# Routing weights of a gated expert phase: built by token and spread by DMA, or masked by name and spread by TensorE

### What is the reference?

```python
h = jax.nn.relu(jnp.einsum('edi,bsi->bsed', proj_in, x))       # E = 8, d = 256, i = 128
o = jnp.einsum('eid,bsed->bsei', proj_out, h)
onehot = jax.nn.one_hot(ensembles, E, dtype=x.dtype)           # ensembles: (64, 64, 64) integers 0..7
gate = jnp.einsum('bks,bkse->bse', weights, onehot)            # weights: ctx_512, (64, 64, 64)
return jnp.einsum('bsei,bse->bsi', o, gate)
```

### What does the change do?

Names and context of one chunk are loaded together, names on 64 partitions and context on the other 64. Four transposes (`turnN`) put tokens on partitions; GpSimd compares the names with `e` and multiplies by the context, 256 elements each, for eight experts at steps 4 to 12 of the chunk before; one VectorE reduction at step 13 sums the 64 products of each token and expert; four transposes at step 15 (`gateT`) turn the sums to 8 x 512; they are stored to device memory and read back, each row by one DMA to all 128 partitions, into four slots of `WB`. The spreading matmuls, VectorE's comparisons, the split of the context and ScalarE's copies of `WB` are gone. Phase 2 fetches only the first chunk's names and context instead of all.

```diff
-            def equal(self, dve, e, c):
-                ...
-                dve.tensor_scalar(self.same[:, e % 2, :], names, float(e), None, ALU.is_equal).then_inc(self.s_same, 1)
-            def mask(self, pool, e, c, q, WBK):
-                ...
-                pool.tensor_tensor(self.masked[:, e % 4, :], self.same[:, e % 2, :], raw(self.chl[:, q, :]),
-                                   ALU.mult).then_inc(self.s_mask, 1)
+            def load(self, sp, c):
+                self.N.wait_read(sp, 2 * c - 2)
+                sp.dma_start(names_i.rearrange("k (b s) -> k b s", s=S), names_of(c)).then_inc(s_names, 16)
+                sp.dma_start(names_ctx[S:P, :].rearrange("k (b s) -> k b s", s=S), context_of(c)).then_inc(s_names, 16)
+
+            def product(self, pool, e, c):
                 if e == 0:
+                    self.N.wait_read(pool, 2 * c)
+                    ...
+                if e < E1:
+                    pool.tensor_scalar(self.prod[:, e, :, :], self.nt[:, :, 0:S], float(e), None, ALU.is_equal).then_inc(self.s_same, 1)
+                if e:
+                    pool.wait_ge(self.s_same, E1 * c + e)
+                    pool.tensor_tensor(self.prod[:, e - 1, :, :], self.prod[:, e - 1, :, :], self.nt[:, :, S:2 * S],
+                                       ALU.mult).then_inc(self.s_prod, 1)
+
+            def sums(self, dve, c):
+                dve.wait_ge(self.s_prod, E1 * c + E1)
+                ...
+                dve.tensor_reduce(self.w[:, :, :].rearrange("p t e -> p e t"), self.prod[:, :, :, :], AX.X,
+                                  ALU.add).then_inc(self.s_sum, 1)
+
+            def spread(self, sp, c, q, s_weighted):
+                self.N.wait_read(sp, 2 * c + 1)
+                sp.dma_start(self.mem[q, :, :], self.wT[q][:, :]).then_inc(self.s_begun, 16)
+                sp.wait_ge(self.s_begun, 16 * (c + 1))
+                sp.sem_inc(self.s_stored, 1)
+                for e in range(E1):
+                    n = c * E1 + e - self.SLOTS
+                    if not (isinstance(n, int) and n < 0):
+                        sp.wait_ge(s_weighted, n + 1)
+                    sp.dma_start(self.WB[:, e % self.SLOTS, :],
+                                 self.mem[q, e:e + 1, :].to_broadcast([P, CW])).then_inc(self.s_wb[e % self.SLOTS], 16)
...
                         do("up", v, c, q)
-                        if v % PER == 0 and (v + PER < NU or not last):
-                            do("mask", *((v // PER + 1, c, q) if v + PER < NU else (0, c + 1, 1 - q)))
-                    if (v - LAG) % PER == 0 and goes(v - LAG):
-                        u, k, r = before(v - LAG)
-                        do("spread", u // PER, k, r)
+                        if first and v == 1:
+                            do("sums", 0, 0, 0)
+                        if first and v == 2:
+                            do("gateT", 1, 0, 0)
+                        if not last and v == 3:
+                            do("turnN", 2 * c + 2, c + 1, 1 - q)
+                        if not last and 4 <= v <= 4 + E1:
+                            do("product", v - 4, c + 1, 1 - q)
+                        if not last and v == 13:
+                            do("sums", 0, c + 1, 1 - q)
                     if goes(v - 1):
                         do("low", *before(v - 1))
...
+                        if v == 15:
+                            do("gateT", 2 * c + 3, c + 1, 1 - q)
...
-                            pe.matmul(WBK.bank(0)[:, :], gates.ones[:, :], gates.masked[:, v % 4, :],
-                                      start=True, stop=True).then_inc(WBK.full, 1)
+                        elif stage == "turnN":
+                            ...
+                            for j in range(CT):
+                                ins = pe.transpose(N.bank(0)[:, j * P:(j + 1) * P], names_ctx[:, j * P:(j + 1) * P], ident[:, :])
+                            ins.then_inc(N.full, 1)
+                        elif stage == "gateT":
+                            pe.wait_ge(gates.s_sum, c + 1)
+                            N.wait_free(pe, v)
+                            for j in range(CT):
+                                ins = pe.transpose(N.bank(0)[0:E1, j * P:(j + 1) * P], gates.w[:, j, :], ident[:, :])
+                            ins.then_inc(N.full, 1)
```

More of the change, by code:

```diff
@@ L851, in _, with glu_phase @@
                         me.wait()
-        def glu_phase(st, items, rows, W1H, W1L, W2H, W2L, W3H, W3L, gates, early, fetches, names, weights):
+        def glu_phase(st, items, rows, W1H, W1L, W2H, W2L, W3H, W3L, gates, early, fetches):
             NU, NS, SLOTS, HD, LAG = NU0, ER + RU, 7, 3, 3
@@ L861, in glu_phase @@
                      16: "weigh", 19: "weightsT"}
-            FETCH, CONTEXT = (7, 10, 13), (9, 12)
+            FETCH = (7, 10, 13, 9, 12)
             LAST = {1: ("t_abs", 0), 2: ("t_abs", 1), 3: ("t_abs", 2), 6: ("t_sum", 0), 9: ("t_scale", 0),
@@ L966, in spread @@
                                 fetch(FETCH.index(s))
[L967 to L970, removed]
                     spread(0, 0)
@@ L1269, in mask @@
-            def mask(self, pool, e, c, q, WBK):
-                n = c * E1 + e
-                if e == 0:
[L1272 to L1275, removed]
-                pool.tensor_tensor(self.masked[:, e % 4, :], self.same[:, e % 2, :], raw(self.chl[:, q, :]),
-                                   ALU.mult).then_inc(self.s_mask, 1)
+                self.nt = sb(st, "nt", [P, CT, 2 * S])
@@ new lines, in __init__ @@
+                self.prod = sb(st, "prod", [P, E1, CT, S])
+                self.w = sb(st, "w_expert", [P, CT, E1])
+                self.wT = [sb(st, f"wT3{q}", [E1, CW]) for q in range(2)]
+                self.SLOTS = 4
+                self.WB = sb(st, "WB3", [P, self.SLOTS, CW])
+                self.mem = nc.dram_tensor("wmem3", [2, E1, CW], fp32, kind="Internal")
+                self.N = Ring(bank[7:8], sem(st, "n_full3"), sem(st, "n_free3"))
+                self.s_real, self.s_prod, self.s_sum, self.s_begun, self.s_stored, self.s_room, self.s_same = (
+                    sem(st, n) for n in ("names_real", "products3", "weights_summed", "store_begun3",
+                                         "weights_stored3", "products_room", "names_equal"))
@@ new lines, in __init__ @@
+                self.s_wb = [sem(st, f"wb3_landed{k}") for k in range(self.SLOTS)]
+            def load(self, sp, c):
[3 more added lines that the diff above has]
+            def product(self, pool, e, c):
+                if e == 0:
+                    self.N.wait_read(pool, 2 * c)
+                    pool.sem_inc(self.s_room, 1)
+                    if not (isinstance(c, int) and c == 0):
+                        pool.wait_ge(self.s_sum, c)
+                        pool.sem_inc(self.s_room, 1)
+                if e < E1:
[4 more added lines that the diff above has]
+                                       ALU.mult).then_inc(self.s_prod, 1)
@@ new lines, in sums @@
+            def sums(self, dve, c):
+                dve.wait_ge(self.s_prod, E1 * c + E1)
+                if not (isinstance(c, int) and c == 0):
+                    self.N.wait_read(dve, 2 * c - 1)
+                dve.tensor_reduce(self.w[:, :, :].rearrange("p t e -> p e t"), self.prod[:, :, :, :], AX.X,
[11 more added lines that the diff above has]
+                                 self.mem[q, e:e + 1, :].to_broadcast([P, CW])).then_inc(self.s_wb[e % self.SLOTS], 16)
@@ L1280, in kernel_program @@
         q_n = [sb(top, "wgate_n", [P, I1 // P, D]), sb(top, "wup_n", [P, I1 // P, D]), sb(top, "wdown_n", [D, I1])]
         WQ, mean_w = [sb(top, n, [P, 4, P], bf16) for n in ("WQg", "WQu", "WQd")], sb(top, "mean_w", [P, 3])
-        later = [nat[:, 0:TILES * BPT * S].bitcast(int32).rearrange("p (b s) -> p b s", s=S),
-                 nat[:, TILES * BPT * S:2 * TILES * BPT * S].rearrange("p (b s) -> p b s", s=S)]
+        names_i = nat[0:S, 0:CW].bitcast(int32)
+        names_ctx = nat[:, CW:2 * CW]
@@ L1286, in kernel_program, with names_of, context_of @@
+        def names_of(c):
+            return itok.rearrange("b k s -> k b s")[:, bass.ds(c * CT * BPT, CT * BPT), :]
+        def context_of(c):
+            return ctx_in.rearrange("b k s -> k b s")[:, bass.ds(c * CT * BPT, CT * BPT), :]
         if phases >= 2:
@@ L1308, in kernel_program @@
                            (q_n[1][:, :, :], w_up.rearrange("(k p) i -> p k i", p=P), s_w1),
-                           (q_n[2][:, :], w_down, s_w1)]
-                glu_phase(st2, items, rows, W1H, W1L, W2H, W2L, W3H, W3L, gates, early, fetches, *later)
+                           (q_n[2][:, :], w_down, s_w1),
+                           (names_i.rearrange("k (b s) -> k b s", s=S), names_of(0), s_names),
+                           (names_ctx[S:P, :].rearrange("k (b s) -> k b s", s=S), context_of(0), s_names)]
+                glu_phase(st2, items, rows, W1H, W1L, W2H, W2L, W3H, W3L, gates, early, fetches)
```

(66 more changed lines are left out.)

### What did one profiled run look like?

How to read it: one execution, slowest core, us unless ns; L and a number is a source line. 1 busy time by engine, 2 the same in 40 slices (tenths; PEclk the granted TensorE clock), 3 DMA queues, 4 the chain that set the end, 5 groups by cost and what they waited for, 6 DMA issues and landing times. The chain is left out here.

```text
span 1121.9 us, 20700 instructions
## 1 busy us (share of the span) xinstructions
PE 1025.9 (91%) x6281; PEld 808.8 (72%) x6287; DVE 836.5 (75%) x1751; ACT 578.6 (52%) x1079; POOL 599.2 (53%) x530
## 2 busy tenths in 40 slices
PE   3799999999998799999999999999979999997665
PEld 3577777777777587878778787878858888885333
DVE  4566776776767557767776767677779999998897
ACT  2343343343343456556565556565545555554686
POOL 3541540550440146565656565655639999997442
PEclk8899999999999999999999999999989999999699
DMA  5550000000000223122222222223100000000001
GB/s 144 136 147 8 15 16 7 14 16 7 14 7 1 67 72 108 57 96 66 86 74 85 73 83 69 89 62 103 49 1 1 1 0 0 0 0 1 11 28 38
DMA packets 72422, 51.89 MB, mean 46 GB/s; under 512 B 38404, under 2 KB 57094, under 8 KB 72374
## 3 DMA queue, kind: packets, MB, share of 16 engines
q1 hardware_dynamic: 71110, 50.45, 15.7%
q10 hardware_dynamic: 1264, 0.85, 0.3%
HBM read 49.04 MB, written 2.24 MB: 46 GB/s over the span
## 5 line engine op out<-in xcount | busy, mean ns | idle before, releaser
L1091 POOL TENSOR_TENSOR act<-act,WB 128x512 f32<-128x512 f32 (+1 forms) x176 | 227.4, 1294 | 183.2 <-ACT act L1053 183.1
L1124 DVE TENSOR_TENSOR HL<-bank,HH 128x512 fp32r<-128x512 f32 x192 | 132.6, 691 | 105.3 <-ACT HH L1058 102.0
L1058 ACT CAST HH<-bank 128x512 fp32r<-128x512 f32 x192 | 112.7, 587 | 110.1 <-DVE bank L1120 102.6
L762 POOL TENSOR_TENSOR QB<-QH,one 128x512 bf16<-128x512 f32 x64 | 65.0, 1043 | 183.3 <-ACT QH L709 183.2
L1053 ACT ACTIVATE act<-bank 128x512 f32<-128x512 f32 x192 | 115.4, 601 | 63.5 <-PE bank L994 57.9
L1120 DVE TENSOR_TENSOR bank<-bank,act 128x512 f32<-128x512 f32 x192 | 132.8, 691 | 10.8 <-POOL act L1091 7.6
L1492 ACT ACTIVATE HH<-bank 128x512 fp32r<-128x512 f32 x128 | 76.8, 600 | 79.4 <-PE bank L1445 78.4
L1276 POOL TENSOR_TENSOR masked<-same,chl 128x512 fp32r<-128x512 f32 x64 | 84.3, 1318 | 17.0 <-DVE same L1267 17.0
L1546 DVE SCALAR_TENSOR_TENSOR HL<-bank,HH 128x512 fp32r<-128x512 f32 x128 | 83.4, 679 | 2.2 <-ACT HH L1492 2.1
L632 PE MATMUL bank<-st_v,PT 128*64 128x130 f32 x1024 | 74.0, 281 | 8.8 <-DVE On L825 6.8
L1525 POOL TENSOR_TENSOR acc<-acc,part 128x512 f32<-128x512 f32 x56 | 78.8, 1407 | 6.0 <-DVE part L1554 5.7
(11 more groups left out here) (251 smaller groups left out, 2595.0 us busy)
## 6 DMA issues: line engine op xcount, KB each, us to landing
WB<-wmem SPq DMA_DIRECT2D x64, 256.0 KB, 3.2
WB<-wmem SPq DMA_DIRECT2D x32, 170.0 KB
X<-in_x SPq DMA_DIRECT2D x4, 512.0 KB, 9.7
st_t<-in_ctx SPq DMA_DIRECT2D x16, 128.0 KB, 2.7
st_v<-in_ctx SPq DMA_DIRECT2D x64, 32.0 KB, 2.2
nat<-in_L_ffn_W SPq DMA_DIRECT2D x4, 512.0 KB
nat<-in_itok_BxS2xS SPq DMA_DIRECT2D x16, 128.0 KB, 3.5
nat<-in_ctx SPq DMA_DIRECT2D x16, 128.0 KB, 6.3
```

The costliest lines, as they stand in the source:

```text
L1058: act.copy(HH[0:m, v % HD, :], U2.bank(v)[0:m, :]).then_inc(s_hi, 1)
L1091: pool.tensor_tensor(act1[0:m, v % HD, :], act1[0:m, v % HD, :], WB[0:m, s % SLOTS, :], ALU.mult).then_inc(s_gated, 1)
L1124: dve.tensor_tensor(HL[0:m, v % HD, :], U2.bank(v)[0:m, :], raw(HH[0:m, v % HD, :]), ALU.subtract).then_inc(U2.free, 1)
```

### How long did it take before?

| what | value |
|---|---|
| time, median of three (all) | 1124.56 us (1124.26 to 1127.13) |
| the profiled execution: its own time; its span | 1123.63 us; 1121.9 us |
| busy over the span: PE, DVE, ACT, POOL | 91%, 75%, 52%, 53% |
| phase 3's spreading matmuls, first and last start | 834.1 us, 1030.0 us |
| busy between 900 and 920 us (20 us): PE, DVE, ACT, POOL | 20.00, 18.69, 11.69, 18.15 us |
| granted TensorE clock, 840 to 1020 us | 1.00 of full speed |

### What was predicted before the run?

TensorE sets the pace, but VectorE's in-order wait for GpSimd's products starves it: seven times 1.7 us, less 2 us in the last chunk, plus about 2 us at the start, 12 us more: 1136 us, range 1117 to 1150 us.

### Did it help?

The kernel now needs 6.4% more time.

The changed kernel takes 1197.3 us (median of four executions; 1195.66 to 1198.93) against 1125.28 us before (median of four beside them): ratio 1.0638, 95% interval 1.0616 to 1.066, 72 us slower. The profiled execution has a span of 1195.1 us. Nearly all of it lies in phase 3 (71.1 us of the 73.2 us between the two spans). Four moments on TensorE's timeline place it: the first matmul up, the first and the last turning of a normalised chunk (step 13), and the last turning back.

A forecast was written before the change was run, and what follows sets the result against it.

The forecast's parts named there:

- 7 chunks of 1.7 us: Phase 3: the next chunk's first matmul waits until 26.6 us, so a chunk takes 26.7 us instead of 25.0.
- 2 us at the start: First chunk: its sum, store and spread stand ahead of its weighing, adding about 2 us.
- TensorE's saving of 1.0 us a chunk: TensorE loses eight spreading matmuls (1.85 us), gains two groups of transposes (0.88 us): about 8 us in all if fed.
- a comparison of 256 elements takes about 0.4 us on GpSimd: GpSimd, chunk before: comparison price taken from 0.70 us for 512 elements; eight comparison-product pairs make 8.8 us.
- The other prices: GpSimd: a product about 0.7 us, normalisation 3.2 us, three additions 4 us.
- the work ahead of the sum: GpSimd's pairs, normalisation and additions: 16 us, ending near 22 us; the sum at step 13 (19 us) waits.
- What follows the sum: VectorE, after the sum ends near 24.5 us, owes remainder, one weighing and XL, 2.1 us, delaying the next chunk's first matmul.
- When the products begin: GpSimd's work cannot begin before the turned names are copied, some 6 us into a chunk of 24 us.
- The other side: GpSimd's pairs take 0.8 instead of 1.1 us, sum precedes XL; 8 us less 2 us remain: 1118 us; faster 0.22.

### Why was the prediction wrong?

The main cause of the slowdown is that VectorE stands, in its program order, at a sum that waits for GpSimd's last product, with work behind it that TensorE needs: TensorE was idle for 7.3 us in each of seven chunks and for 7.1 us at the start. With the reduction alone made to read other data, and all of GpSimd's work kept, the kernel took 1128.9 us instead of 1197.3 us. The prediction named this wait and its direction, but forecast 12 us (1136 us) and measured 72 us; its range ended at 1150 us. In its own terms it added 7 chunks of 1.7 us, less 2 us in the last chunk, plus 2 us at the start; measured in this phase were 7 chunks of 9.4 us, less 3 us, plus 8.5 us (71 us).

- **TensorE's saving of 1.0 us a chunk.** Right as arithmetic: eight matmuls at 0.23 us are gone, a group of transposes took 0.41 us (912.51 to 912.92 us). It shortened no chunk: the length of a chunk went by GpSimd's work and what follows it, and what TensorE saved only made it wait sooner.
- **The step that failed first: a comparison of 256 elements takes about 0.4 us on GpSimd.** It took 0.85 us. The figure came from a row of 0.70 us for 512 elements, and that row was a multiplication followed by an addition; in a run that put other forms in place of five of a chunk's eight comparisons, exactly this pair took 0.405 us for 256 elements, a comparison or a subtraction 0.85 us. The other prices held: product 0.73 us (forecast 0.7), normalisation 3.1 us (3.2), three additions 3.9 us (4). So the work ahead of the sum was 19.6 us instead of 16 us, 20.0 us with the gaps between instructions. With the 64 comparisons left out (54.1 us of GpSimd's time) the kernel took 1143.8 us, 53.5 us less. At this exchange of about one for one, 64 comparisons that were 0.45 us too long come to 29 us, an estimate: about half of the 61 us by which the forecast fell short.
- **What follows the sum.** Forecast: the next chunk's first matmul is late because of `XL`, the low part of its input, 4.6 us after the last product. TensorE stopped earlier, at a matmul down of step 15, and then still had three matmuls and the turning of the gates to do: 5.8 us from the last product (900.18 us) to the next chunk's first matmul (906.00 us). VectorE did nothing for 6.71 us, though the `HH` of its next remainder was made by 893.82 us at the latest. The Trainium skill (PSUM — Partial Sum Buffer, section Engine vs sequencer instructions) says that the queues of ScalarE, VectorE and GpSimd are strictly in order; this trace agrees, with these 6.71 us.
- **The clock was left out.** After each idle time of 7.3 us TensorE ran at half clock for some 5 us (granted clock 0.50; 0.43 us a matmul for 0.23 us), which cost 2.5 us a chunk: 1.0 us of it ahead of the next chunk's first matmul, 1.5 us behind it.
- **When the products begin.** Forecast: 6 us into a chunk, as soon as the turned names are copied. They began at 8.6 us. The copy was done at 7.8 us (913.78 us), half clock included, but in GpSimd's order the addition of the last expert of the chunk before stands ahead of the products, and it waited 2.16 us for VectorE and ended at 914.64 us. The forecast had no term for it.
- **A chunk, added up.** Forecast: 6 us until the products begin, 16 us of GpSimd's work, 4.6 us from its end to the next chunk, 26.6 us. Measured: 8.6, 20.0 and 5.8 us, 34.4 us; successive chunks were 34.3 us apart.
- **The start.** Forecast 2 us, measured 8.5 us: the first chunk's sum began only at 839.1 us, and TensorE stood 7.1 us in order at the turning of the gates, with matmuls behind it that needed no gate.
- **Store and spread by DMA**, feared only at the start, were no cause: with the spread reading rows that wait for no gate, the kernel took 1193.9 us, and TensorE's idle times of 7.3 us stayed.
- **The other side (1118 us, if the sum came in time).** Even with the sum waiting for nothing the kernel took 1128.9 us: comparisons, products, additions and normalisation are 24.8 us a chunk, GpSimd is busy for 96% and chunks are 25.3 us apart, where they were 24.9 us apart before. In this order of the stages there was nothing to win with this much work on GpSimd. Whether a later place of the sum in VectorE's order would have kept the old time stays open: no run shows it.

### What carries over to other kernels?

A wait in the middle of an in-order engine's list costs what stands behind it: before a reduction is put there, add up the producer's list up to its last part, with all that stands between, and compare that with the moment when the engine gets there. Work that was spread evenly over the steps and is then bundled ahead of one wait can cost far more than its busy time says: GpSimd's comparisons and products took 101.0 us where its masks had taken 84.3 us, and the kernel lost 72 us. Take an instruction's price only from a row with the same operations, and when a TensorE that sets the pace gets a gap, look for a half-clock stretch behind it (2.5 us after each 7.3 us here).

### What was not expected of the hardware?

- GpSimd's scalar instruction depends strongly on its operations: for 256 float32 elements on 128 partitions, multiplication then addition 0.405 us, comparison alone 0.85 us, subtraction alone 0.85 us, comparison then multiplication 1.07 us; reading 64 of every 128 elements made no difference (0.405 and 0.405 us, 0.857 and 0.851 us). Why the forms differ is not shown. The Trainium skill (GPSIMD Engine Reference, section 3.1 Elementwise — side-by-side cycle accounting) has 769 ns for 512 elements in the best case; half of it, 0.38 us, is an estimate for 256. The multiplication with addition comes near that (0.405 us), and for 512 elements it took less than the page's figure (0.70 us); a comparison or a subtraction took more than twice the estimate.
- After 7.3 us of idle time TensorE's spacing went from 0.23 to 0.43 us, its two levels of 2.4 and 1.2 GHz, each time. With the comparisons left out, an idle time of 2.66 us was followed by half speed at 886.41 us (first matmul 0.79 us, granted clock 0.50 up to 889.57 us) and by full speed at 914.97 us (0.50 us, granted clock 1.00).
